# Causal mask of a group's first and third score step by copy and GpSimd selection

**Profile.** How to read it: one execution, slowest core, us unless ns; L and a number is a source line. 1 busy time by engine, 2 the same in 40 slices (tenths; PEclk the granted TensorE clock), 3 DMA queues, 4 the chain that set the end, 5 groups by cost and what they waited for, 6 DMA issues and landing times. The chain is left out here.

```text
span 2112.1 us, 43720 instructions
## 1 busy us (share of the span) xinstructions
PE 2017.9 (96%) x13467; PEld 1317.1 (62%) x13467; DVE 1892.3 (90%) x4307; ACT 1283.9 (61%) x2171; POOL 1037.6 (49%) x1645
## 2 busy tenths in 40 slices
PE   5999999999998999999999999999998899999999
PEld 3888888888883333333333333333336788888888
DVE  7899999999988898898998898999864899999997
ACT  4445544545762777777777777777785345555553
POOL 5788888885654011111111111111111688888885
PEclk9999999999997999999999999999999999999999
DMA  6000000002685454445554444554425000000000
GB/s 204 18 0 0 0 0 0 0 1 103 224 264 149 109 139 125 131 125 134 141 139 124 128 130 129 143 138 124 125 74 196 27 21 20 20 17 17 20 20 26
DMA packets 134836, 184.99 MB, mean 88 GB/s; under 512 B 24928, under 2 KB 76512, under 8 KB 134368
## 3 DMA queue, kind: packets, MB, share of 16 engines
q1 hardware_dynamic: 132000, 182.11, 30.2%
q10 hardware_dynamic: 2688, 1.05, 0.2%
HBM read 113.90 MB, written 85.98 MB: 95 GB/s over the span
## 5 line engine op out<-in xcount | busy, mean ns | idle before, releaser
L1836 POOL TENSOR_SCALAR_AFFINE_SELECT diag_scores<-diag_scores 128x256 f32<-128x256 f32 (+1 forms) x192 | 95.0, 495 | 584.0 <-ACT diag_scores L1799 580.0
L1337 DVE CUSTOM_DVE_ANT_0 gu_ps<-gu_ps,mask_qk 128x512 f32<-128x512 f32 (+2 forms) x515 | 293.5, 596 | 72.7 <-PE gu_ps L1315 71.8
L1801 ACT ACTIVATE probs<-hT_ps 128x512 f32<-128x512 f32 (+3 forms) x320 | 273.8, 856 | 128.8 <-PE hT_ps L1681 74.2
L1315 PE MATMUL gu_ps<-k_stack,q_stack 96*128 96x512 bf16 (+3 forms) x1000 | 316.4, 345 | 22.2 <-DVE part_max L1337 9.5
L1700 PE MATMUL gu_ps<-probs,v_group 128*17 128x512 f32 (+3 forms) x3072 | 310.8, 492 | 2.5 <-ACT probs L1806 1.3
L928 PE MATMUL gu_ps<-wguT_hi,ffn_xT_hi 128*128 128x512 f32 (+1 forms) x768 | 310.5, 404 | 1.1 <-DVE ffn_xT_lo L697 1.1
L928 PE MATMUL gu_ps<-wguT_hi,ffn_xT_lo 128*128 128x512 f32 (+1 forms) x768 | 289.2, 377 | 0.0
L928 PE MATMUL gu_ps<-wguT_lo,ffn_xT_hi 128*128 128x512 f32 (+1 forms) x768 | 288.9, 376 | 0.0
L1801 ACT ACTIVATE probs<-av_ps 128x512 f32<-128x512 f32 (+3 forms) x320 | 274.9, 859 | 0.5 <-PE av_ps L1681 0.5
L912 ACT ACTIVATE ffn_z<-xs,ffn_shift,ffn_rstd 128x256 f32 (+1 forms) x128 | 76.9, 601 | 324.1 <-POOL ffn_shift L779 324.1
L1315 PEld LDWEIGHTS gu_ps<-k_stack,q_stack 96*128 96x128 bf16 x1000 | 91.4, 97 | 289.3 <-DVE part_max L1337 157.1
(11 more groups left out here) (222 smaller groups left out, 5081.4 us busy)
## 6 DMA issues: line engine op xcount, KB each, us to landing
q_stack<-q_parts SPq DMA_DIRECT2D x192, 128.0 KB, 3.4
k_stack<-k_parts SPq DMA_DIRECT2D x192, 128.0 KB, 3.5
o_all<-o_sb SPq DMA_DIRECT2D x64, 256.0 KB
q_parts<-qkv_parts SPq DMA_DIRECT2D x32, 384.0 KB, 2.7
k_parts<-qkv_parts SPq DMA_DIRECT2D x32, 384.0 KB, 2.7
v_ones<-qkv_vst SPq DMA_DIRECT2D x16, 544.0 KB, 3.9
v_group<-v_ones SPq DMA_DIRECT2D x32, 272.0 KB, 4.4
xs<-in_L_attn_x SPq DMA_DIRECT2D x8, 1024.0 KB, 8.2
```

Source lines behind the costliest of these rows:

```text
L1315: mm = T.matmul(out[:, e, :], qs[0:STACK, h0 + e, t * P:(t + 1) * P], ks[0:STACK, h0 + e, c * CHUNK:c * CHUNK + w], start=True, stop=True)
L1337: last = V.tensor_tensor_reduce(out=ps[:, e * w:(e + 1) * w], in0=ps[:, e * w:(e + 1) * w], in1=mask_qk[:, CHUNK - w:CHUNK], scale=1.0, sc ...
L1801: S.activation(probs[:, pair, i % 2, :, first:w], scores[pair][:, :, first:w], ACT.Exp, scale=DH ** -0.5).then_inc(s[pr], 1)
L1836: G.affine_select(out=block_of, in_=block_of, compare_op=ALU.is_ge, fill=MASKED, base=0, pattern=[[0, 2], [0, count], [1, P]], channel_mul ...
```

**Old kernel.**

- median of 3 runs: 2109.53 us (2107.82 to 2112.45)
- the profiled execution: 2113.86 us, span 2112.1 us
- TensorE (PE) busy: 2017.9 us, 96%
- VectorE (DVE) busy: 1892.3 us, 90%
- ScalarE (ACT) busy: 1283.9 us, 61%
- GpSimd (POOL) busy: 1037.6 us, 49%
- granted TensorE clock: 0.989 of full speed

**Reference program.**

```python
q = (x @ Wq.T).reshape(B, T, H, Dh).transpose(0, 2, 1, 3)
k = (x @ Wk.T).reshape(B, T, H, Dh).transpose(0, 2, 1, 3)
v = (x @ Wv.T).reshape(B, T, H, Dh).transpose(0, 2, 1, 3)
logits = jnp.einsum('bhqd,bhkd->bhqk', q, k) * Dh ** -0.5
logits = jnp.where(jnp.triu(jnp.ones((T, T), dtype=bool), k=1), neg, logits)
attn = softmax(logits)
out = jnp.einsum('bhqk,bhkd->bhqd', attn, v)
```

**Change tried.** The copied, selected form is used for steps 0 and 2 too, so that only step 1 keeps the mask product. The exponentials of the two pairs' copied columns become one instruction, which waits for both selections. GpSimd's multiplication with the inverse sums (`divide`) moves from the end of a group, for the group before, to behind the selection of step 2, for the group before that one.

```diff
-            DIAG = [i for i in range(HALF, NS) if on_diag[i]]
+            DIAG = [i for i in range(NS) if on_diag[i] and i != 1]
+            DIVIDE_STEP = 2
...
                             if i in DIAG:
-                                once(pe, "diag", n * (2 * len(DIAG)), 2 * DIAG.index(i) + 2)
+                                once(pe, "diag", n * len(DIAG), DIAG.index(i) + 1)
...
                                 if first:
-                                    for pair in range(2):
-                                        once(act, "causal", n * (2 * len(DIAG)), 2 * d + pair + 1)
-                                        S.activation(probs[:, pair, i % 2, :, 0:first],
-                                                     diag_scores[:, pair, :, 0:first],
-                                                     ACT.Exp, scale=DH ** -0.5).then_inc(s["diag"], 1)
+                                    once(act, "causal", n * (2 * len(DIAG)), 2 * d + 2)
+                                    S.activation(probs[:, :, i % 2, :, 0:first], diag_scores[:, :, :, 0:first],
+                                                 ACT.Exp, scale=DH ** -0.5).then_inc(s["diag"], 1)
...
                         def group(b, g, last):
+                            prev = before(b, g)
                             for d in range(len(DIAG)):
                                 causal(b, g, d)
-                            if before(b, g):
-                                divide(pool, *before(b, g))
+                                if DIAG[d] == DIVIDE_STEP and prev and before(*prev):
+                                    divide(pool, *before(*prev))
 
                         groups(pool, group)
+                        divide(pool, *before(*LAST))
```

**Predicted.** The prediction took TensorE to bound the attention (busy 193.7 of 200 us). A gain of 0.36 us a group over 32 groups, 11.5 us, less 1 for the last group, gave 2099 us, range 2091 to 2108.

**Effect.** The edit hardly moved the run time (-0.44%).

The changed kernel takes 2101.79 us (median of 5 runs, 2098.81 to 2102.28), the kernel before 2110.52 us beside it (5 runs, 2107.82 to 2112.45): 8.7 us less, a ratio of 0.9956 with a 95% interval of 0.9941 to 0.9970. The change makes the kernel faster by 0.44%, inside the forecast range and 2.8 us above the point.

A forecast was written before the change was run, and what follows sets the result against it.

The forecast's parts named there:

- What a product is worth: Mask products in steps 0 and 2: 0.06 us each to the next matmul's start, eight give 0.48 us a group.
- What is lost to a wait: Step 0: two products ahead of the unit waiting for VectorE's bank probably give nothing, 0.12 us lost, leaving 0.36 a group.
- ScalarE's new work: Copies and joined exponentials in two steps add at most 2.8 us a group, with no new TensorE wait before the last group.
- the joining: One exponential for both pairs' copied columns: saves about 0.2 us in each of steps 4 and 8, somewhat more in 6.
- the 24.3 that the forecast allowed for: ScalarE's work in us a group: from 21.4 it was to stay below 24.3, clear of the group's 28.6.
- The way to a slower kernel that the forecast feared most: Step 0's two copies (0.76 us) delay scores or values: 0.28 us a group, 9 us slower, 2118.5; over 0.2% slower: chance 0.12.
- The place of the multiplication: GpSimd, nearly idle: its moved multiplication no longer stands before step 0's selections; no size given.
- the ends: Last group, without units to hide ScalarE: about 1 us lost; the first group was given no loss.

**Why the prediction was right, and which term was off.**

**The main cause.** The kernel is 8.7 us faster (ratio 0.9956, 0.9941 to 0.9970) because eight mask products a group left the queue of TensorE, the engine that bounds the attention (busy 193.7 of 200 us before and after). A group takes 28.44 us instead of 28.80, from one of its marks to the next (a mark is the start of an instruction that ScalarE runs once a group, the cast of the next group's maxima). With the products only left out and nothing put in their place it takes 28.44 us too, so the gain in these groups is the queue's alone and the work put in the products' place costs them nothing.

**What a product is worth.** The forecast read 0.06 us from the start of a mask product to the next start, and not the 0.22 us of its row. That held: 0.24 us for the four of step 2, seen in the step's length (2.27 to 2.03 us) and in a kernel that changed step 2 alone (28.56 us a group, 0.24 less than before). Step 0 gave the other 0.12 us, two products' worth.

**What is lost to a wait.** The forecast counted two of step 0's four products as worth nothing, since the unit behind them waits for VectorE to free its bank. Leaving out just these two left the group at 28.80 us, and the unit's start at 1.14 us into the step. So 0.36 us a group, as forecast: 30 groups went from 863.9 to 853.2 us.

**ScalarE's new work.** The forecast said that it makes no new wait in the steady groups. It held: ScalarE's busy time rose from 150.1 to 160.4 us of 200 with no effect on a group's length. Nor did the joining matter there: with one exponential for each pair again, in place of the joined one, it was 162.6 us, and the group still 28.44. The forecast had priced the joining at 0.2 us a step or more, by the mean durations of the rows. But neighbouring instructions of ScalarE overlap in their rows: two of these exponentials back to back show 0.74 us together, not twice 0.432, against 0.63 for the joined one. Over the stage each joining saved 0.06 us. That misreading did no harm, as ScalarE had room: its work rose from 21.6 to 22.8 us a group, below the 24.3 that the forecast allowed for. The way to a slower kernel that the forecast feared most, that the two copies ahead of the exponentials hold back the next scores or values, did not show either. (It put a group at 28.6 us by counting groups in 800 us; the marks give 28.80, and none of its terms depends on that.)

**The place of the multiplication.** The forecast mentioned in half a sentence that GpSimd's multiplication with the inverse sums moves out of the way. That is a condition of the whole change: with the multiplication put back to a group's end the kernel took 2242.0 us in one run, 140 us more than the changed kernel. It waits there for a DMA until step 1 of the next group, the selections of step 0 stand behind it, and behind those ScalarE's joined exponential and the copy that frees the bank for TensorE's values. Seven groups held back in this way at full clock took 31.1 to 31.7 us instead of 28.44; in 22 others the granted clock fell to 0.50 for some us besides, and they took 32.4 to 34.8. A GpSimd that is 15% busy in this stage was no sign that its order is free.

**The term that was mis-sized: the ends.** The forecast took 0.36 us for each of 32 groups, 11.5 us, and gave back 1 us for the last. The first group was in that sum as a gain of 0.36 us. It lost 2.6 us in the two traces (31.8 to 34.3). Two things come together there.

The first is the table of the exponential. Before, ScalarE's first work in the attention was an exponential, whose table load of 1.28 us fell into a wait for data (the load ended at 678.2 us, the exponential started at 686.6). Now it is a copy, and the table load comes after it, with the scores waiting. With a small exponential put ahead, so that the table was loaded early, the first exponential of step 1 started 0.64 us sooner, counted from the mark, and the first group took 32.8 us. The Trainium skill has in "ScalarE: Activation LUTs", What ACT_TABLE_LOAD costs, about 1283 ns for the load; the row here is 1.28 us. It adds about 1380 ns of drain, which no row here shows: the load ends at 685.22 us and the exponential starts at 685.24. By its section Step-by-step: what each stage is for, the load is placed right before the exponential that needs it, and that is where the trace has it, behind the copy.

The second is the clock. From 660 us on the granted clock is 0.50 (the lower of its two levels, 1.2 GHz), and it rises to 1.00 within the first group, with TensorE busy throughout the last microseconds before it: 17.2 us behind the first group's mark before, 22.8 us in the changed kernel, 20.3 us with the early table. The rest of the 2.6 us, about 1.9, comes with that later rise.

The last group has no units (the products for the row maxima of coming groups) for TensorE to do meanwhile. From the last mark to the last copy it took 34.6 us, against 32.4 with the products left out and nothing in their place, so the new work costs 2.2 us there rather than 1. Of this 1.7 us is the joined exponential, which waits for both selections (32.9 us with two exponentials). But leaving out the products gives more there too, 33.9 us before to 32.4 us, so that the last group lost 0.7 us net, near the 0.64 that the forecast's two terms (0.36 gained, 1 lost) come to. That this net came out is luck.

**The sum.** 10.7 us for 30 groups, less 2.6 for the first, less 0.7 for the stretch after the last mark: 7.4 us. The medians differ by 8.7 us, with an interval of 6.3 to 12.5, so both 7.4 and the forecast's 10.5 lie in it. The spans of the two traces differ by 11.8 us (2112.1 and 2100.3): beyond the 7.4 us, the first mark comes 3.0 us earlier, ahead of any changed instruction, and the stretch behind the last copy is 1.4 us shorter. In the eight traces of this case the first mark lies anywhere from 668.8 to 671.9 us, though nothing ahead of it was changed.

**What stays open.** Whether the late table also makes the clock rise late, or whether that is chance. The three kernels with the load behind the copy have the three latest rises (22.8 to 23.7 us behind the mark) and the longest first groups (34.3 to 34.7 us), which speaks for a link. But the five with the early load differ among themselves too, from 17.2 to 20.4 us in the rise and from 31.8 to 33.2 us in the group, and there is one trace of each.

**What to carry to other kernels.**

Price a small matmul by the distance between starts, not by its own duration, and then look for the next wait behind it in the same queue: what stood ahead of a wait that lasted longer was worth nothing here. Before work is given to an idle engine, look at what it does in order and which of its instructions waits for a DMA; that one must move out of the way. A gain per iteration is not yet the kernel's: the first and the last iteration have other neighbours, and a changed first instruction can pull a table load onto the path. And when a wait is added to TensorE, allow for more than its length: the granted clock may fall with it.

**What the runs showed of the hardware.**

The steady groups repeat to 0.02 us, so one trace tells 28.44 from 28.56 us a group, where 15 runs of one kernel scatter from 2108.2 to 2116.6 us.

Two exponentials of 256 elements on ScalarE, 0.432 us each in the rows, took 0.74 us back to back and 0.63 us as one of 512: rows of neighbouring instructions overlap, and their durations do not add up.

A plain copy from PSUM on ScalarE ran ahead of the exponential's table load and needed none of its own (copy at 683.55, load at 683.94 us).

Waits of TensorE of 2.4 to 4.8 us in a stream of matmuls were followed by a fall of the granted clock to 0.50 in 22 groups of 29; in the seven without a fall they lasted 2.4 to 3.0 us. The eight values products behind the wait took up to 1.91 us at the lower clock and 1.05 us at the higher.
